# Merging the head of a state-space block (input norm and decay projection) into the block itself, batch by batch

## Chip, cores and metric

One core of one Trainium2 chip. The metric is the device time of one execution in microseconds (us), from the profiler's view of that core; the kernel before took 2779.68 us as the median of three runs. Engines are named as in the profile: PE is TensorE, DVE VectorE, ACT ScalarE, POOL GpSimd, SP the engine that issues the DMAs.

## The reference, cut to what matters

A residual stream x of 2 batches x 512 tokens x 512 channels goes through four blocks; each adds the layer norm of its output to x. Only the first block (a Mamba-2 layer: 128 heads in 8 groups, chunks of 128 tokens) is touched:

```python
xn = _layernorm(x)                                  # the input norm
proj = einsum('bsd,ed->bse', xn, in_proj_w)         # gate, hBC, dt
dt = clip(softplus(dt + dt_bias), 0, 100)
A_cum = cumsum(dt * -exp(A_log))                    # per chunk of 128 tokens, per head
L = exp(segsum(A_dt)); decay_states = exp(A_cum[-1] - A_cum)
Y = Y_diag(C, B, L, hs*dt) + C @ states * exp(A_cum) + hs * D
out = groupnorm(Y * silu(gate)) * norm_w @ out_proj_w.T
x = x + _layernorm(out)
```

The dt projection has 128 outputs, one per head; gate and hBC have 18432 together. The decays are small: 128 heads x 1024 tokens, in four forms by token and two by head.

## The kernel before

`build` (L2292) runs four blocks one after the other; between two blocks all engines meet at a barrier.

1. `constants_block` (L116): POOL makes the identity and the causal mask.
2. A block of SP alone: x (2 MB) is loaded whole and waited for (L2302 to L2306).
3. `norm_block` (L135), as "n0": moments of the 8 token tiles on DVE, the root on ACT (Sqrt) with DVE's reciprocal, normed tiles `xn`, four transposes per tile on PE (L273), ACT's copy to `xT` (L243) and to the rounded high part `xh` (L247), and the low part `xl = xT - xh` on DVE and POOL in turns (L175).
4. `decay_block` (L290): POOL clears `acc`; SP loads the dt weights, bias and A_log; PE projects in plain float32 from `xT` (L361); ACT makes softplus (Abs, Exp, Ln, L380 to L389); DVE clips, multiplies by -exp(A_log) and scans 8 chunks (L407 to L420); SP writes the scanned rows to DRAM in 8 DMAs (L335); PE turns 16 tiles one at a time (L370), ACT copies each (L393); the last decay of every chunk is turned (L373), written to DRAM and read back spread over the partitions (L338, L340); ACT's Exp of all, then 16 DMAs of exp rows and 4 of per-token factors (L346 to L352). SP waits until all have landed, the semaphores are cleared and the engines meet again.
5. `mamba_block` (L427), and the other layers behind it in the same block of engines.

`mamba_block` works through Q = 16 steps q (group x batch). A step projects 8 gate tiles (`gate`, L646 on) and then CT = 10 own tiles (C, B and 8 of hs; `own`). Every tile is `step`: 4 x 3 products of 128x128 by 128x512 (`product`, L107: high x high, high x low, low x high). Its weight item comes by SP into a ring of three, ACT rounds it (`high_part`, L785), POOL makes the rest (`low_part`, L921). A gate tile leaves its bank by ACT's Silu (`gate_out`, L776), an own tile by ACT's first tap (L831), three taps on DVE (`convolve`, L1000), ACT's Silu (L844) and PE's turn (L677). Gate tile j waits for the Silu of tile j-2, own tile n for the convolution of tile n-4. `clipped` and `decays` (L795, L805: 16 Relus and one large Exp) turn the decay rows into L, `mixed` on DVE multiplies them by the scores, `values` (L1028) multiplies hs by dt. In the first step of each group ACT and DVE also split the output weights (`out_high` L812, `out_low` L1061). The order on each engine is written out by hand, and an engine that waits holds all that stands behind it.

At the start of `mamba_block` ACT rounds two items, does the 8 gate tiles with one further item each, and then `clipped(0, 0)` and `decays(0, 0)`, before its first own tile. SP loads three items, the group's constants, four factors (`small_of`), the first 1 MB of decay rows (`rows_of`), further items.

Of the kernel before, what the change touches and what calls it, by code (L numbers as in the profile page):

```python
# [57 lines left out]
class Signal:  # L58


    def __init__(self, sem):
        self.sem, self.base = sem, 0


class Kernel:


    def __init__(self, nc, dram):
        self.nc, self.dram = nc, dram
        self.whole = ExitStack()  # L70
        self.turned_count = 0
        self.sems = []
        self.norm_signals = [Signal(self.sem("norm_" + n)) for n in (
            "x_in", "eps_set", "moments", "root", "inverse", "offset", "shifted", "x_even", "x_odd", "x_out", "stats2",
            "moments2", "root2", "inverse2", "normed", "turned", "moved", "high", "low", "cleared")]

    def sem(self, name):

        self.sems.append(self.nc.alloc_semaphore(name=name))
        return self.sems[-1]  # L80

    def clear(self):

        self.nc.clear_and_free_semaphores(self.sems)
        self.nc.all_engine_barrier()
        self.sems = []
# [29 lines left out]
def constants_block(k):  # L116

    nc = k.nc
    ident_zero, ident_done, mask_one, mask_done = map(k.sem, (
        "ident_zero", "ident_done", "mask_one", "mask_done"))  # L120
    with nc.Block() as block:
        @block.gpsimd
        def _(pool):
            pool.memset(k.ident[:, :], 0.0).then_inc(ident_zero, 1)
            pool.memset(k.causal[:, :], 1.0).then_inc(mask_one, 1)
            pool.wait_ge(ident_zero, 1)
            pool.affine_select(out=k.ident[:, :], in_=k.ident[:, :], compare_op=ALU.not_equal, fill=1.0,
                               base=0, pattern=[[-1, P]], channel_multiplier=1).then_inc(ident_done, 1)

            pool.wait_ge(mask_one, 1)  # L130
            pool.affine_select(out=k.causal[:, :], in_=k.causal[:, :], compare_op=ALU.is_ge, fill=0.0,
                               base=0, pattern=[[1, P]], channel_multiplier=-1).then_inc(mask_done, 1)


def norm_block(k, name, y, x_src, x, out=None, turned=None, split=None, ahead=None, clear=False):  # L135


    nc = k.nc

    (x_in, eps_set, mom, root, inv, offset, shift, x_even, x_odd, x_out, stats2, mom2, root2, inv2, normed, turned_s,  # L140
     moved, high, low, cleared) = k.norm_signals
    from_dram = x_src is not None
    with ExitStack() as ctx:
        sb = lambda n, shape: ctx.enter_context(nc.sbuf_tensor(f"{name}_{n}", shape, F32))
        mv = sb("mv", [P, NT, 2])
        sd = sb("sd", [P, NT])
        rs = sb("rs", [P, NT])
        off = sb("off", [P, NT])
        st2 = sb("st2", [P, NT, 6])
        mv2 = sb("mv2", [P, NT, 2])  # L150
        sd2 = sb("sd2", [P, NT])
        rs2 = sb("rs2", [P, NT])
        eps = sb("eps", [P, 1])
        xn = sb("xn", [P, 2, D])
        res = sb("res", [P, NT, D]) if from_dram and y is not None else x
        pt = [ctx.enter_context(nc.psum_tensor(f"{name}_pt{i}", [P, KD, P], F32)) for i in range(2)]
        block = ctx.enter_context(nc.Block())

        def x_wait(engine, t):

            new = x_odd if t % 2 else x_even
            engine.wait_ge(new.sem, new.base + t // 2 + 1)

        def add(engine, t):
            if from_dram and t < 2:
                engine.wait_ge(x_in.sem, x_in.base + 16)
            engine.wait_ge(shift.sem, shift.base + t + 1)
            engine.tensor_tensor(x[:, t, :], res[:, t, :], y[:, t, :],
                                 ALU.add).then_inc((x_odd if t % 2 else x_even).sem, 1)

        def low_part(engine, t):

            ts = slice(t * P, (t + 1) * P)
            engine.wait_ge(high.sem, high.base + t + 1)
            engine.tensor_tensor(split[1][:, :, ts], turned[:, :, ts], plain(split[0][:, :, ts]),  # L175
                                 ALU.subtract).then_inc(low.sem, 1)

        @block.sync
        def _(sp):
            if from_dram:  # L180
                sp.dma_start(res[:, :, :], x_src.rearrange("(t p) d -> p t d", p=P)).then_inc(x_in.sem, 16)
            if ahead is not None:
                ahead(sp)
            if out is not None:
                for t in range(NT):
                    x_wait(sp, t)
                    sp.dma_start(rows(out, t), x[:, t, :]).then_inc(x_out.sem, 16)
                sp.wait_ge(x_out.sem, x_out.base + 16 * NT)

        @block.vector  # L190
        def _(dve):
            dve.memset(eps[:, :], EPS).then_inc(eps_set.sem, 1)
            if y is not None:
                for t in range(NT):
                    dve.bn_aggr(mv[:, t, :], k.stats[:, t, :]).then_inc(mom.sem, 1)
                dve.wait_ge(root.sem, root.base + 1)
                dve.reciprocal(rs[:, :], sd[:, :]).then_inc(inv.sem, 1)
                dve.wait_ge(inv.sem, inv.base + 1)
                dve.scalar_tensor_tensor(out=off[:, :], in0=mv[:, :, 0], scalar=-1.0, in1=rs[:, :],
                                         op0=ALU.mult, op1=ALU.mult).then_inc(offset.sem, 1)  # L200
            elif from_dram:
                dve.wait_ge(x_in.sem, x_in.base + 16)
            for t in range(NT + 1):
                if y is not None and t % 2 == 0 and t < NT:
                    add(dve, t)
                if turned is not None and t:
                    if y is not None:
                        x_wait(dve, t - 1)
                    dve.bn_stats(st2[:, t - 1, :], x[:, t - 1, :]).then_inc(stats2.sem, 1)
            if turned is not None:  # L210
                for t in range(NT):
                    dve.wait_ge(stats2.sem, stats2.base + t + 1)
                    dve.bn_aggr(mv2[:, t, :], st2[:, t, :]).then_inc(mom2.sem, 1)
                dve.wait_ge(root2.sem, root2.base + 1)
                dve.reciprocal(rs2[:, :], sd2[:, :]).then_inc(inv2.sem, 1)
                dve.wait_ge(inv2.sem, inv2.base + 1)
                for t in range(NT):
                    if t >= 2:
                        dve.wait_ge(turned_s.sem, turned_s.base + t - 1)
                    dve.tensor_scalar(xn[:, t % 2, :], x[:, t, :], mv2[:, t, 0:1], rs2[:, t:t + 1],  # L220
                                      ALU.subtract, ALU.mult).then_inc(normed.sem, 1)
                    if split is not None and t >= 4 and t % 2 == 0:
                        low_part(dve, t - 4)
                if split is not None:
                    for t in range(NT - 4, NT, 2):
                        low_part(dve, t)

        @block.scalar
        def _(act):
            act.wait_ge(eps_set.sem, eps_set.base + 1)  # L230
            if y is not None:
                act.wait_ge(mom.sem, mom.base + NT)
                act.activation(sd[:, :], mv[:, :, 1], ACT.Sqrt, bias=eps[:, 0:1]).then_inc(root.sem, 1)
                act.wait_ge(offset.sem, offset.base + 1)
                for t in range(NT):
                    act.activation(y[:, t, :], y[:, t, :], ACT.Identity, bias=off[:, t:t + 1],
                                   scale=rs[:, t:t + 1]).then_inc(shift.sem, 1)
            if turned is not None:
                act.wait_ge(mom2.sem, mom2.base + NT)
                act.activation(sd2[:, :], mv2[:, :, 1], ACT.Sqrt, bias=eps[:, 0:1]).then_inc(root2.sem, 1)  # L240
                for t in range(NT):
                    act.wait_ge(turned_s.sem, turned_s.base + t + 1)
                    act.activation(turned[:, :, t * P:(t + 1) * P], pt[t % 2][:, :, :],  # L243
                                   ACT.Copy).then_inc(moved.sem, 1)
# [6 lines left out]
        def _(pool):  # L251
            if y is not None:
                for t in range(1, NT, 2):
                    add(pool, t)
# [2137 lines left out]
```

## Time and profile before

| what | us |
|---|---|
| median of three runs (2779.07 to 2779.86) | 2779.68 |
| the profiled execution, by its own time | 2772.47 |
| its span, first to last instruction | 2770.6 |
| outside the span | 1.9 |
| PE, DVE, ACT, POOL busy in the span | 2567.4, 2022.5, 1764.8, 1066.6 |
| mean granted clock of PE, as a share of 2.4 GHz | 0.973 |

All times of rows are microseconds from the first instruction of the profiled execution. It ran 7.2 us under the median; a difference worked out in it is put onto the median. "Busy" does not mean useful: matmuls are pipelined and their ends modelled. A share over the whole span says little of a change at its beginning; the stretch from 0 to about 171 us is the one to look at.

### The profile page before, as it was taken

The page shows a single profiled execution, that of the slowest core. Times are in us where ns is not written, and L with a number is a line of the kernel's source. Part 1 is how long each engine was busy: PE and PEld are TensorE (multiplying, and loading weights), DVE is VectorE, ACT ScalarE, POOL GpSimd, SP SyncE. Part 2 cuts the span into 40 slices and gives each one's busy share as a digit, 9 for nine tenths or more (in the row PEclk, how much of TensorE's full clock was granted, in tenths as well). Part 3 has the DMA queues.
Part 4 walks back from the last instruction along what each step waited for, and adds up shares of the span by engine and source line. Part 5 has one row for each costly group of instructions (what it writes and reads, how often), then busy time and mean ns, then how long its engine had stood idle before and what let it go on. Part 6 is the DMA issues. An engine that isn't in the chain of part 4 may idle for free.

```text
span 2770.6 us, 37920 instructions
## 1 busy us (share of the span) xinstructions
PE 2567.4 (93%) x13348; PEld 2054.1 (74%) x13348; DVE 2022.5 (73%) x2867; ACT 1764.8 (64%) x3561; POOL 1066.6 (38%) x711
## 2 busy tenths in 40 slices
PE   3699999999999999999999996799989999999996
PEld 1477777877877777777777775688768888888874
DVE  3187787787787777778778777654477887787777
ACT  3476685686676676677667666799445555555554
POOL 1265465456456546546536643100321111101102
PEclk7799999999999999999999998899999999999998
DMA  1442342343343343334333432443101111001000
GB/s 51 139 137 92 119 132 95 118 152 93 108 139 98 114 136 97 123 124 117 122 105 113 122 116 91 119 115 92 48 23 39 39 39 39 16 23 39 16 1 31
DMA packets 168618, 244.59 MB, mean 88 GB/s; under 512 B 47720, under 2 KB 115440, under 8 KB 158064
## 3 DMA queue, kind: packets, MB, share of 16 engines
q1 hardware_dynamic: 168432, 242.18, 28.2%
q8 instruction: 108, 1.77, 0.3%
q14 instruction: 78, 0.64, 0.1%
HBM read 236.89 MB, written 5.25 MB: 87 GB/s over the span
## 4 chain that ended last, share of the span: by engine, by line
PE 73%; DVE 13%; issue 4%; POOL 3%; ACT 3%; DMA 0%; DVEq 0%; SPq 0%; POOLq 0%; ACTq 0%
PE mb L111 11%; PE mb L113 11%; PE mb L112 11%; PE bank L111 7%; PE bank L113 7%; PE bank L112 7%; PE pair L1870 3%; PE mb L735 3%; DVE tmp L1000 2%; PE mb L747 2%; PE mb L757 2%; POOL uT L943 2%; DVE hs L1028 2%; PE bank L1881 2%; PE mb L677 1%
## 5 line engine op out<-in xcount | busy, mean ns | idle before, releaser
L921 POOL TENSOR_TENSOR in_wl<-ring,in_wh 128x512 fp32r<-128x512 f32 x288 | 424.2, 1474 | 612.2 <-ACT in_wh L785 611.5
L111 PE MATMUL mb<-xh,in_wh 128*128 128x512 f32 x1152 | 478.9, 416 | 34.9 <-POOL in_wl L921 33.2
L1000 DVE SCALAR_TENSOR_TENSOR tmp<-mb,cw,tmp 128x511 f32<-128x511 f32 (+2 forms) x480 | 357.5, 747 | 180.3 <-ACT tmp L831 168.5
L112 PE MATMUL mb<-xl,in_wh 128*128 128x512 f32 x1152 | 456.6, 396 | 0.0
L113 PE MATMUL mb<-xh,in_wl 128*128 128x512 f32 x1152 | 456.5, 396 | 0.0
L795 ACT ACTIVATE mix<-mix,msmall 128x128 f32<-128x128 f32 x1024 | 306.1, 388 | 45.0 <-DMA mix<-decay_rows 44.9
L831 ACT ACTIVATE tmp<-mb,cw 128x512 f32<-128x512 f32 x160 | 124.6, 779 | 269.6 <-PE mb L113 269.6
L111 PEld LDWEIGHTS mb<-xh,in_wh 128*128 128x128 f32 x1152 | 218.2, 189 | 89.4 <-issue 46.9
L113 PEld LDWEIGHTS mb<-xh,in_wl 128*128 128x128 f32 x1152 | 217.4, 189 | 52.0
L112 PEld LDWEIGHTS mb<-xl,in_wh 128*128 128x128 f32 x1152 | 218.2, 189 | 46.4 <-issue 3.6
L2157 ACT ACTIVATE sc<-sc,nb 128x256 f32<-128x256 f32 (+1 forms) x256 | 120.2, 471 | 160.6 <-DVE nb L1998 160.6
L1703 POOL TENSOR_TENSOR wl<-wqkv,wh 128x512 fp32r<-128x512 f32 x48 | 62.5, 1316 | 406.4 <-ACT wh L2124 406.4
L111 PE MATMUL mb<-m_woh,m_uh 128*128 128x512 f32 x512 | 209.4, 409 | 0.0
L943 POOL TENSOR_SCALAR uT<-uT,skip 128x512 f32<-128x512 f32 x128 | 204.0, 1596 | 0.8 <-PE mb L677 0.8
L112 PE MATMUL mb<-m_wol,m_uh 128*128 128x512 f32 x512 | 203.7, 398 | 0.0
L113 PE MATMUL mb<-m_woh,m_ul 128*128 128x512 f32 x512 | 203.6, 398 | 0.0
L785 ACT ACTIVATE in_wh<-ring 128x512 fp32r<-128x512 f32 x288 | 178.3, 619 | 17.4 <-DMA ring<-in_w_in 17.4
L111 PE MATMUL bank<-xh,wh 128*128 128x512 f32 x384 | 161.9, 422 | 0.0
L113 PE MATMUL bank<-xh,wl 128*128 128x512 f32 x384 | 152.1, 396 | 0.0
L112 PE MATMUL bank<-xl,wh 128*128 128x512 f32 x384 | 151.8, 395 | 0.0
L1016 DVE TENSOR_TENSOR mix<-mix,BTt 128x2048 f32<-128x2048 f32 x64 | 146.4, 2288 | 5.3 <-ACT mix L805 4.7
L1526 ACT ACTIVATE z<-z 128x768 f32<-128x768 f32 x196 | 147.1, 835 | 0.0
(237 smaller groups left out, 5999.7 us busy)
## 6 DMA issues: line engine op xcount, KB each, us to landing
ring<-in_w_in SPq DMA_DIRECT2D x288, 256.0 KB, 3.9
mix<-decay_rows SPq DMA_DIRECT2D x64, 1024.0 KB, 5.6
tmp<-exp_rows SPq DMA_DIRECT2D x96, 256.0 KB, 3.9
wraw<-in_w_out SPq DMA_DIRECT2D x64, 256.0 KB, 4.2
wqkv<-in_w_qkv SPq DMA_DIRECT2D x8, 1536.0 KB, 6.5
q<-in_codes SPq DMA_DIRECT2D x14, 768.0 KB, 6.8
am<-in_scales SPq DMA_DIRECT2D x28, 384.0 KB, 5.1
wo<-in_w_o SPq DMA_DIRECT2D x8, 1024.0 KB, 4.7
```

The lines of the kernel that those rows point to most:

```text
L111: pe.matmul(out, lh, rh, start=start, stop=False)
L112: pe.matmul(out, lh, rl, start=False, stop=False)
L113: return pe.matmul(out, ll, rh, start=False, stop=stop)
L785: act.activation(wh[:, it % 2, :], ring[:, it % RING, :], ACT.Copy).then_inc(w_high, 1)
L795: last = act.activation(mix[:, n % 2, h, :], mix[:, n % 2, h, :], ACT.Relu, bias=small[:, q % 2, AC, c, h:h + 1], scale=-1.0)
L831: act.activation(tmp[:, n % TMP, :], step_bank[n % 4][:, :], ACT.Identity, bias=cw[:, n, TAPS:TAPS + 1], scale=cw[:, n, TAPS - 1:TAPS]).th ...
L921: pool.tensor_tensor(wl[:, it % 2, :], ring[:, it % RING, :], plain(wh[:, it % 2, :]), ALU.subtract).then_inc(w_low, 1)
L943: pool.tensor_scalar(uT[:, j, :], uT[:, j, :], skip[:, q // B % 2, 2 * j:2 * j + 1], None, ALU.mult).then_inc(skipped, 1)
L1000: ins = dve.scalar_tensor_tensor(out=tmp[:, n % TMP, a:], in0=step_bank[n % 4][:, 0:512 - a], scalar=cw[:, n, TAPS - 1 - a:TAPS - a], in1= ...
L1016: dve.tensor_tensor(mix[:, n % 2, :, :], mix[:, n % 2, :, :], BTt[:, chunk(c)].unsqueeze(1).broadcast_to([P, GH, P]), ALU.mult).then_inc(m ...
L1526: act.activation(z[e][:, cols], q[e][:, cols] if i == 0 else z[e][:, cols], ACT.Prelu, bias=shift, scale=scale, alpha=bend).then_inc(bent, 1)
L2157: last = act.activation(sc[:, s % 2, h, w], sc[:, s % 2, h, w], ACT.Exp, bias=nb[:, s % 2, h:h + 1], scale=SCALE, accum_out=sm[:, s % 2, h ...
```

## The change

The constants, the load of x, the input norm and the decay work are no blocks any more. They are issued inside `mamba_block`, each batch of 512 tokens (4 tiles) by itself, between the gate tiles and own tiles of step 0, with one counting semaphore per engine (`head_steps` lists the order of the increments; DV, AC_, PT, PL are its counts). Every barrier ahead of the block goes.

- x is loaded into `acc` in two halves of 1 MB. The root is POOL's power -0.5 (`x_root`). The transposes' bank is rounded by ACT straight to `xh` and DVE subtracts it straight into `xl`; `xT` is gone.
- The dt weights are split as the others (`wdh`, `wdl`) and the projection is 12 products per batch (`dt_project`).
- Scratch lies in parts of `sgT`, `state`, `hs`, `woh` and `wol` that step 0 does not need yet. `gate_out(1, j)` therefore waits for the decays' DMAs.
- ACT issues the DMAs that write the decays: 7 per batch in place of 28 for both on SP (plus the two of the last decay). The rows lie by chunk and head in DRAM; the blocks read back are of the same size.
- The last decay is spread over the partitions by one product with a matrix whose last row is one (`spread_last`).
- `clipped(0, 0)` and `decays(0, 0)` move from behind the gates to the last own tile of step 0; `small_of(0)` and the first two `rows_of` on SP to the own tile 4.
- `acc` is not cleared; group 0 writes it instead of adding.

```diff
-        constants_block(k)
-        ... the block that loads x, norm_block(k, "n0", ...), decay_block(k, xT, x), k.clear()
+        # inside mamba_block
 SP:
-        for it in range(3):
-            item(it)
+        x_batch(0, x0_in)
+        item(0)
+        item(1)
+        sp.dma_start(wdt..., dr["w_dt"]); dt_bias; a_log
+        item(2)
+        x_batch(1, x1_in)
         group_of(0)
-        small_of(0)
-        rows_of(0, 0)
...
 PE:
+        for t in range(BT_):
+            x_turn(t)
+        dt_project(0)
         for j in range(GT):
             gate(0, j)
+            if j == 1:
+                x_turn(4)
+                x_turn(5)
+            if j == 2:
+                turn_decays(0)
+            if j == 3:
+                spread_last(0)
+            if j == 4:
+                x_turn(6)
+                x_turn(7)
+        dt_project(1)
         for q in range(Q):
             for n in range(CT):
                 own(q, n)
+                if q == 0 and n == 4:
+                    turn_decays(1)
+                if q == 0 and n == 6:
+                    spread_last(1)
...
 ACT:
         high_part(0)
         high_part(1)
+        act.wait_ge(dt_in, 48)
+        act.activation(a_neg, a_log, ACT.Exp)
+        act.activation(wdh, wdt, ACT.Copy)
+        for t in range(BT_):
+            x_high(t)
+        soft_plus(0)        # Identity, Abs, Exp, Ln
         for j in range(GT):
             gate_out(0, j)
             high_part(j + 2)
-        clipped(0, 0)
-        decays(0, 0)
+            if j == 2:
+                by_token(0)     # DMA of rows, Exp, two copies, four DMAs
+                x_high(4)
+                x_high(5)
+            if j == 4:
+                x_high(6)
+                x_high(7)
+                last_ones(0)    # two Exps, two DMAs
         ... in step 0, behind the Silu of own tile n - 1:
+                if q == 0:
+                    if n == 1:
+                        soft_plus(1)
+                    if n == 4:
+                        by_token(1)
+                    if n == 6:
+                        last_ones(1)
+                    if n == 9:
+                        clipped(0, 0)
+                        decays(0, 0)
...
 POOL:
+        identity, last_row, causal mask
         low_part(0)
         low_part(1)
+        x_root(0)
+        wdl = wdt - wdh
         for it in range(2, GT + 2):
             low_part(it)
+            if it == 3:
+                x_root(1)
...
 DVE:
+        dve.memset(one, 1.0)
+        dve.wait_ge(h_act, AC_["a_exp", 0])
+        dve.tensor_scalar(a_neg, a_neg, -1.0, None, ALU.mult)
+        x_moments(0)
+        x_tiles(0)          # norm 0, 1, 2, low 0, norm 3, low 1, 2, 3
+        decay_scan(0)       # softplus, clip, times a_neg, 4 scans
+        x_moments(1)
+        x_tiles(1)
+        left(0)
         for q in range(Q):
             for n in range(CT):
                 convolve(q, n)
+                if q == 0:
+                    if n == 2:
+                        decay_scan(1)
+                    if n == 6:
+                        left(1)
...
+            if q < B:
+                dve.tensor_scalar(acc[:, r, :], out_bank[:, :], rr[:, r:r + 1], None, ALU.mult)
+                return
```

The waits that matter below: `x_turn(t)` waits for norm t and, from t = 2 on, for low t-2 (two banks); `x_norm(t)` for the root of its batch and turn t-2; `dt_project(b)` for the last low part of its batch; `soft_plus(b)` for that projection; `turn_decays(b)` for the scans; `by_token(b)` for the turns; `spread_last(b)` for `by_token`; `left(b)` for ACT's Exp of the spread decay.

## Rows read from the trace of the kernel before

**Rows 1.** The page: the chain that ended last, share of the span by engine.
```profile
PE 73%; DVE 13%; issue 4%; POOL 3%; ACT 3%; DMA 0%; DVEq 0%; SPq 0%; POOLq 0%; ACTq 0%
```
**Rows 2.** Windows: length, busy time (instructions) of each engine, PE's clock, DMA.
```profile
0.00:84.00 84.00, 22.20 (x65) 11.85 (x65) 21.07 (x44) 26.61 (x47) 10.89 (x13) 0.72 0.24 72
...
89.50:115.20 25.70, 25.70 (x97) 19.83 (x98) 0.00 (x0) 8.22 (x15) 10.12 (x8) 0.88 0.58 177
115.20:158.00 42.80, 36.09 (x166) 28.75 (x165) 27.74 (x40) 31.39 (x57) 23.65 (x17) 0.92 0.30 89
```
**Rows 3.** Chain of waits from 0 to 130 us: start, length, what.
```profile
90.26 0.43 PE mb L112
...
114.96 0.24 PE mb L113
...
116.34 4.68 ACT mix L795 x16
...
124.14 0.76 ACT tmp L831
...
125.50 1.28 POOL in_wl L921
```
**Rows 4.** Timeline from 0 to 70 us: start, length, engine, line, operation.
```profile
0.78 0.20 POOL L124 MEMSET ident<- 128x128 f32 x1 [0.29 <-POOLq L2381]
...
2.09 0.45 SPq L2305 DMA_DIRECT2D x<-in_x  x1
11.20 4.84 DVE L209 BATCH_NORM_STATS2 n_st<-x 128x6 f32<-128x512 f32 x8
...
19.14 5.09 PE L273 MATMUL n_pt<-ident,n_xn 128*128 128x128 f32 x20 [19.14 <-DVE n_xn L220]
...
49.55 1.22 DVE L407 SCALAR_TENSOR_TENSOR dt_dt<-dt_v,dt_va 128x1024 f32<-128x1024 f32 x1 [18.00 <-ACT dt_va L389]
...
52.46 2.63 DVE L420 TENSOR_TENSOR_SCAN dt_ac<-dt_ones,dt_ad 128x128 f32<-128x128 f32 x8
```
**Rows 5.** Page, DMA issues: KB each, median us from issue to landing.
```profile
x<-in_x SPq DMA_DIRECT2D x1, 2048.0 KB, 8.6
...
decay_small<-small SPq DMA_DIRECT2D x3, 512.0 KB, 4.4
...
decay_small<-ac_tok SPq DMA_DIRECT2D x1, 512.0 KB, 2.8
...
a_log<-in_a_log SPq DMA_DIRECT2D x1, 0.5 KB, 2.3
```
**Rows 6.** Groups by line and form: busy us, mean ns | idle before.
```profile
L380 ACT ACTIVATE dt_v<-pd,dt_bias 128x512 f32<-128x512 f32 x2 | 1.4, 688 | 12.5 <-PE pd L361 12.5
...
L389 ACT ACT_TABLE_LOAD x1 | 1.3, 1283 | 0.0
...
L1329 POOL TENSOR_TENSOR n_rs<-n_var,minus_half 128x4 f32<-128x4 f32 x2 | 2.4, 1194 | 13.5 <-DVE n_var L1272 13.5
```
**Rows 7.** Timeline of SP, 54 to 91 us: start and length of DMA issues.
```profile
55.12 3.65 SPq L335 DMA_DIRECT2D decay_rows<-dt_ac  x8
...
65.03 11.02 SPq L346 DMA_DIRECT2D exp_rows<-dt_v  x16
76.09 0.45 SPq L348 DMA_DIRECT2D decay_small<-ac_tok  x1
...
83.94 2.22 SPq L523 DMA_DIRECT2D ring<-in_w_in  x3
```
**Rows 8.** Windows around the stall at 121 us; PE's clock is the third figure from the end.
```profile
122.00:123.00 1.00, 0.00 (x0) 0.00 (x0) 0.00 (x0) 0.99 (x2) 0.00 (x0) 0.94 0.00 0
...
129.00:130.00 1.00, 1.00 (x4) 0.76 (x4) 0.94 (x2) 0.00 (x0) 0.00 (x0) 0.64 0.88 225
```
**Rows 9.** Timeline of ACT and DVE at the end of step 0's own tiles.
```profile
157.37 0.63 ACT L844 ACTIVATE uT<-tmp 128x512 f32<-128x512 f32 x1 [1.49 <-DVE tmp L1000]
...
157.85 0.74 DVE L1061 SCALAR_TENSOR_TENSOR m_wol<-wraw,normw,m_woh 128x512 fp32r<-128x512 f32 x1
...
161.04 1.28 DVE L1028 TENSOR_TENSOR hs<-mb,msmall 128x512 f32<-128x512 f32 x2
```

More of the change, by code:

```diff
@@ L70, in __init__ @@
         self.whole = ExitStack()
[L71 to L75, printed above, removed]
-    def sem(self, name):
[L79 to L86, printed above, removed]
+    def sem(self, name):
+        return self.nc.alloc_semaphore(name=name)
     def keep(self, name, shape, dt=F32):
@@ L135, in norm_block @@
[L135 to L244, printed above, removed]
-                    if split is not None:
-                        act.wait_ge(moved.sem, moved.base + t + 1)
-                        act.activation(split[0][:, :, t * P:(t + 1) * P], turned[:, :, t * P:(t + 1) * P],
-                                       ACT.Copy).then_inc(high.sem, 1)
-        @block.gpsimd
[L251 to L254, printed above, removed]
-            if clear:
-                pool.wait_ge(x_even.sem, x_even.base + NT // 2)
-                pool.wait_ge(x_odd.sem, x_odd.base + NT // 2)
-                pool.memset(y[:, :, :], 0.0).then_inc(cleared.sem, 1)
-            if split is not None:
-                for t in range(1, NT, 2):
-                    low_part(pool, t)
-        @block.tensor
-        def _(pe):
-            if turned is None:
-                return
-            for t in range(NT):
-                pe.wait_ge(normed.sem, normed.base + t + 1)
-                if t >= 2:
-                    pe.wait_ge(moved.sem, moved.base + t - 1)
-                for c in range(KD):
-                    last = pe.transpose(pt[t % 2][:, c, :], xn[:, t % 2, c * P:(c + 1) * P], k.ident[:, :])
-                last.then_inc(turned_s.sem, 1)
-    counts = {eps_set: 1}
-    if from_dram:
-        counts[x_in] = 16
-    if y is not None:
-        counts |= {mom: NT, root: 1, inv: 1, offset: 1, shift: NT, x_even: NT // 2, x_odd: NT // 2}
-    if out is not None:
-        counts[x_out] = 16 * NT
-    if turned is not None:
-        counts |= {stats2: NT, mom2: NT, root2: 1, inv2: 1, normed: NT, turned_s: NT, moved: NT}
-    if split is not None:
-        counts |= {high: NT, low: NT}
-    for signal, count in counts.items():
-        signal.base += count
@@ L815, in _, with last_ones @@
+        def last_ones(b):
+            act.wait_ge(h_pe, PT["last", b])
+            act.activation(eal, bank[7][:, :], ACT.Exp).then_inc(h_act, 1)
+            act.wait_ge(h_dve, DV["left", b])
+            act.activation(dec, dec, ACT.Exp).then_inc(h_act, 1)
+            act.wait_ge(h_act, AC_["exp_left", b])
+            small_out_of(EAL, b, eal)
+            small_out_of(DEC, b, dec)
         high_part(0)
         high_part(1)
+        act.wait_ge(dt_in, 48)
+        act.activation(a_neg, a_log, ACT.Exp).then_inc(h_act, 1)
@@ L1085, in _, with x_moments @@
         dve.memset(k.half[:, :], -0.5).then_inc(set_s, 1)
+        def x_moments(b):
+            ts = range(b * BT_, (b + 1) * BT_)
+            dve.wait_ge(x1_in if b else x0_in, 16)
+            for t in ts:
+                dve.bn_stats(n1.st[:, t, :], acc[:, t, :]).then_inc(h_dve, 1)
+            for t in ts:
+                dve.wait_ge(h_dve, DV["moments", t])
+                dve.bn_aggr(n1.mv[:, t, :], n1.st[:, t, :]).then_inc(h_dve, 1)
+            dve.wait_ge(h_dve, DV["mean", ts[-1]])
+            dve.tensor_scalar(n1.var[:, ts[0]:ts[-1] + 1], n1.mv[:, ts[0]:ts[-1] + 1, 1], EPS, None,
+                              ALU.add).then_inc(h_dve, 1)
```

373 lines of the change are left out of this document (200 added, 173 removed).

## The prediction, made before the changed kernel was run

> **What bounds the kernel now.** I read the chain of waits first: over the span 73% of it is PE [rows 1], so a saving counts only where PE waits. The windows show where that is: in the first 84 us PE is busy 22.2 us, and no step of the block has begun; from 89.5 us the eight gate tiles run without a gap (25.7 of 25.7 us), and the stretch to 158.0 holds step 0's own tiles, 36.1 of 42.8 us [rows 2]. So the change works on 89.5 us of head and on two stretches, of 25.7 and 42.8 us, into which the head's work moves. From step 1 on nothing changes that the trace shows to matter: the blocks read from DRAM keep their size, and an add that becomes a multiplication is one DVE instruction either way. I therefore lay the new order out by hand up to one mark, DVE's pair of hs products behind the first mixing (161.04 us [rows 9]); what the mark gains is the forecast. All marks "at t" below are mine.
>
> **Prices.** A tile step is 12 products of 0.24 us, 2.8 us; at the low clock of 1.2 GHz 0.43 each, 5.1 us [rows 3]. An activation on 512 columns is 0.6 to 0.7 us, a table load 1.28, POOL's power on 4 columns 1.2 [rows 6], a low part 1.3 [rows 3]. The first five transposed tiles took 5.1 us [rows 4]: 1.0 each, 1.15 with the waits. The scan chain for one batch is half of 2.63 plus half of three operations, the first of them 1.22 [rows 4]: 2.9 us. A low clock lasts: with PE idle from 121 us the clock fell within 122 to 123, and with products from 126.9 it rose inside 129 to 130 [rows 3, 8], so about 2.9 us of products at half speed, 1.3 us lost, after each longer gap. No DMA issued by ACT is in this trace. SP's issues of the same writes cost 0.46 (rows), 0.69 (exp rows), 0.45 us (factors) [rows 7]. I take these as ACT's; the lower end is nothing, the upper the time to landing, 2.8 us [rows 5]. The nearest row is SP's, since it is the same transfer.
>
> **Head.** SP starts at 0.8, where POOL's first memset stands [rows 4]. The 2 MB of x landed after 8.6 us [rows 5]; half of it I put at 6.0, so 6.8. But DVE first waits for ACT's Exp of A_log, and that for three DMAs behind x and two items: issued by 3.9 (0.45 for x [rows 4], 0.74 an item [rows 7]), 2.3 us if alone [rows 5], 8.5 when queued. With a table load (1.28) DVE begins at 10.5. Moments of four tiles are half of 4.84 [rows 4] and 0.4 for the means, the power 1.2: 14.6; first normed tile at 15.2. Two banks of turn, ACT's high, DVE's low take 2.5 us a tile, twice, and the odd tiles lie one turn behind: 21.4. The projection, with the clock low for its first 2.9 us, takes 4.4: the first gate product at 25.8 against 89.5, **-63.7**. Ends: 3.6 better (DMAs not queued, full clock), 5 worse (x does not land ahead of what is issued behind it).
>
> **Gates.** Gates 0 and 1 end at 31.4. Then PE stands at turn 4: ACT's softplus (three activations, a load, Ln) ends at 29.9, DVE's scans 32.8, moments and root 36.9, norm 37.5. At the low clock two turns (2.3) and gate 2 (4.1) end at 43.9, turning the decays (0.9) and gate 3 at 47.6. ACT meanwhile does Silu 2 and an item (45.1), one DMA, a load, Exp and two copies (48.7), four DMAs (2.3 us) to 51.0, two high parts to 52.2, a load, Silu 3 and item 5 to 54.5. PE: the spread product after 48.7, gate 4 to 52.5, turns 6 and 7 to 54.7, gate 5 when POOL has low part 5: 55.8 to 58.6. ACT: Silu 4, item 6, two high parts (56.8), load and Exp (58.7), DVE's subtraction and a second Exp (60.0), two DMAs (60.9), a load, Silu 5, item 7 (63.3). So gate 7 starts at 64.6 behind gate 6 (61.4), ends at 68.1 with part of it at the low clock, and the second projection at 70.9. From 25.8 that is 45.1 for 25.7: **+19.4**.
>
> **Own tiles.** Before, this stretch opened with 7.8 us on ACT, Relus, load and Exp (116.3 to 124.1 [rows 3]); they now stand at tile 9. Tiles 0 and 1 end at 76.5. ACT: tap, item, Silu 78.4; softplus 83.6; tap, item, load, Silu 86.7. PE has done tiles 2 and 3 and stands at the turn until then; tile 4 at the low clock ends at 91.4. ACT to 93.9, the second by-token part (5.8) to 99.7, tile 5 with a load to 102.8, tile 6 to 104.6, the second pair of Exps and two DMAs (4.2) to 108.8, tile 7 with a load to 112.6. Tile 9 on PE: 113.1 to 116.6. Tap, item and Silu 8 to 118.4, the 7.8 us, the fourth output weight (0.7) to 127.0; DVE's low part of it 0.7 [rows 9], mask and mixing 2.6: the mark at 130.4. From 70.9 that is 59.5, for 45.8 before (115.2 to 161.04): **+13.7**.
>
> The edits that cost nothing: SP's reads of 2 MB of decay rows stand ahead of item 5 and wait for ACT's writes; both are covered while PE stands at 82 to 87, and if they weren't, their 6 us would hold item 5. The gates of step 1 wait for the last decay DMA, issued near 109 and landed (2.8 us [rows 5]) well before 129. The memset of `acc` and the clear of semaphores lay inside the 63.7.
>
> **Sum.** -63.7 + 19.4 + 13.7 = **-30.6 us**. The profiled execution ran 2772.5 and would run 2741.9; on the median of 2779.7, 7.2 us higher, 2749.1. What is late next is ACT: PE's remaining gaps (about 23 us) all end on it or on what it feeds.
>
> One rule speaks against this. No row shows ACT standing still around a load: the one of the softplus has 0.0 us of idle ahead of it [rows 6]. The Trainium skill ("ScalarE: Activation LUTs", "What ACT_TABLE_LOAD costs") puts a drain of some 1.38 us beside the 1.28 of the load, at every switch of set; by that the thirteen added loads on the path (two in the head, four among the gates, seven among the own tiles) would cost 17.9 us more and the sum would be -12.7.
>
> **Rivals.**
> - *Slower: ACT's DMAs hold ACT.* If each issue keeps ACT until its data has landed (2.8 to 4.4 us [rows 5]; I take 3.6) instead of 0.52 on the mean, 14 of them cost 43 us more: -30.6 + 43 = +12.5, 2792 us. It ends above no change from 3.1 us an issue on. For it: unobserved here, and writes to DRAM. Against: SP issued three items in 2.2 us [rows 7], with none landed yet. 4%.
> - *No gain: the clock stays low* from the head to the mark, since PE works in pieces there. 20 steps cost 2.33 us more each, 46.6; 6.3 are in my sum and about 8 vanish in PE's gaps: +32, 2781 us. Against: the rise inside 129 to 130 came within three microseconds of dense products [rows 8]. 4%.
> - *Loads cost double.* If ACT has to run empty for as long again at each of the thirteen loads that the change puts on the path, 13 x 1.28 = 16.6: 2765.7 us. Against: the 0.0 us [rows 6]. 5%.
> - *Better cover.* ACT's DMAs cost ACT nothing (-7.3) and the clock never falls (-6.3): 2735.5 us. For: the rows of issues are of SP, which computes nothing beside them [rows 7]. 10%.
> - That the head doesn't shorten, because x lands late, changes only the 5 us above; the barriers do go, so the change does what it says.
>
> **How the numbers follow.** The forecast has 77%, the rivals 10, 5, 4 and 4. The forecast's own range takes the ends of the head (-3.6, +5), of the clock (-6.3, +5) and of ACT's DMAs (-7.3, and +6.7 at 1 us each): together about 10 each way, 2739 to 2759. To hold 8 in 10 with the better cover and the doubled loads I give 2735 to 2767. A measurement here tells 0.2% (5.6 us) from no change. Faster takes the forecast, better cover and doubled loads, 0.92; the low clock is the same, 0.04; the held ACT is slower, 0.04.
>
> **What would show it.** Right: first gate product near 26 us; PE gaps ahead of turn 4 (about 6 us), gate 7 (3 us) and the turn of tile 1 (near 82 to 87 us); DVE's hs pair of step 0 near 130 us; ACT's issues 0.4 to 0.7 us; step 1 and all later steps as long as before. Wrong: a first gate beyond 31, gaps on ACT around loads, an issue on ACT above 1 us, the clock low for most of 26 to 130 us, a step after the first of other length.

## The result, and the profile after

The changed kernel took 2746.8 us on the median of four runs (2741.33 to 2750.08), against 2779.77 us for the kernel before in the same job (2779.07 to 2784.1): a ratio of 0.9882, 95% interval 0.9862 to 0.9901. That is 27.5 to 38.4 us less, and the forecast of 30.6 us less lies inside. The profiled execution took 2747.84 us, its span 2746.0 us. Of all executions of the changed kernel and its variants below one, in part 8, ran in a slow state (3204.3 us at a granted clock of 0.748), and it is left out there.

The first view is the windows, cut at the three marks of the sum. Columns: length, busy time (instructions) of PE, PE's weight loads, DVE, ACT and POOL, PE's clock, DMA share, GB/s.

```profile
0.00:26.56 26.56, 9.18 (x29) 6.98 (x30) 8.88 (x22) 5.66 (x9) 6.12 (x13) 1.00 0.44 140
26.56:71.05 44.49, 33.27 (x136) 25.55 (x134) 12.09 (x25) 23.97 (x35) 11.37 (x9) 0.88 0.29 89
71.05:129.94 58.89, 40.08 (x184) 31.38 (x182) 35.45 (x51) 45.93 (x73) 22.39 (x17) 0.93 0.39 123
```

Set against [rows 2]: the first gate product, at 89.5 us before, stands at 26.56. The gates with what now runs among them take 44.49 us instead of 25.7, and the own tiles up to DVE's hs pair take 58.89 us instead of 45.84. The sum is -62.94 + 18.79 + 13.05 = -31.1 us at the mark; the forecast was -63.7 + 19.4 + 13.7 = -30.6.

The second view is the timeline of the same execution, 0 to 62 us: start, length, engine, line, operation, and in brackets the idle time before it and what ended that.

```profile
9.39 0.20 ACT L665 ACTIVATE state<-state 128x1 f32<-128x1 f32 x1 [0.73 <-DMA state<-in_a_log]
...
9.69 2.46 DVE L988 BATCH_NORM_STATS2 n_st<-x 128x6 f32<-128x512 f32 x4
...
15.31 1.97 PE L444 MATMUL mb<-ident,hs 128*128 128x128 f32 x8 [15.31 <-DVE hs L1001]
...
21.49 0.80 PE L92 MATMUL mb<-xh,m_woh 128*128 128x512 f32 x1 [1.41 <-DVE xl L1007]
...
26.56 0.40 PE L92 MATMUL mb<-xh,in_wh 128*128 128x512 f32 x1
...
28.14 0.63 ACT L624 ACTIVATE sgT<-sgT 128x512 f32<-128x512 f32 x1
...
28.79 1.28 ACT L627 ACT_TABLE_LOAD   x1
...
30.09 0.72 ACT L627 ACTIVATE sgT<-sgT,state 128x512 f32<-128x512 f32 x1
...
34.88 2.44 DVE L988 BATCH_NORM_STATS2 n_st<-x 128x6 f32<-128x512 f32 x4
...
39.54 1.97 PE L444 MATMUL mb<-ident,hs 128*128 128x128 f32 x8 [7.21 <-DVE hs L1001]
...
45.33 0.41 ACTq L636 DMA_DIRECT2D row_decays<-sgT  x1
...
45.74 0.62 ACT L578 ACTIVATE in_wh<-ring 128x512 fp32r<-128x512 f32 x1
...
49.30 1.33 ACTq L647 DMA_DIRECT2D exp_rows<-sgT  x2
50.67 1.13 ACTq L630 DMA_DIRECT2D decay_small<-sgT  x2
51.84 1.09 ACT L611 ACTIVATE xh<-mb 128x512 fp32r<-128x512 f32 x2 [2.57 <-issue]
```

Three things are to be seen. The head is set by the DMA of A_log: ACT waits for it until 9.39, and DVE's moments stand behind that Exp although nothing in them needs it. ACT passes through a table load without a stop: Exp ends at 28.77, the load runs 28.79 to 30.07, Ln starts at 30.09. And ACT's own DMAs stop it only where they have to wait for its own results: the four issues from 49.30, which stand behind a wait for the two copies, cost it 2.57 us, while the one at 45.33 runs during the Silu and costs nothing: the item behind it starts at 45.74, 0.50 after the Silu's start, as it does at 32.12 and 32.62 with no issue between.

The third view is the waits of PE from 73 to 131 us (total, times, longest), which holds the remainder of the own tiles.

```profile
PE mb L405 <- ACT uT L703: 14.4, 3, 8.5
PE mb L405 <- ACT BTt L703: 4.0, 1, 4.0
```

The 4.0 is the softplus of batch 1 ahead of the turn of tile 1, foretold for 82 to 87 and found at 83.10 to 87.06. The 8.5 is the wait ahead of the last turn, while ACT does the Relus and the Exp of step 0.

So the mark came as forecast, but between the two profiled executions the span fell by only 24.6 us (2770.6 to 2746.0). These are two single executions: the one before ran 7.2 us under its median and the one after 1.0 over its own, and the medians lie 33.0 us apart, more than the mark gained. The 6.5 us that the profiles lack lie behind the mark. I count a step from POOL's first product of hs and the last decays in it to the first one in the next step: from the first to the last of these, 15 steps later, the profiled execution before took 1520.19 us and the one after 1524.61, 4.4 more; the tail behind it took 1087.95 and 1090.03, 2.1 more. Of the 4.4, step 1 alone has 1.47: 101.92 us against 100.45. The next view shows why: the timeline of the changed kernel around the mark.

```profile
118.10 4.77 ACT L588 ACTIVATE mix<-mix,msmall 128x128 f32<-128x128 f32 x16
...
128.70 1.11 PE L405 MATMUL mb<-ident,uT 128*128 128x128 f32 x4 [8.46 <-ACT uT L703]
...
129.94 1.28 DVE L921 TENSOR_TENSOR hs<-mb,msmall 128x512 f32<-128x512 f32 x2
...
131.36 2.28 POOL L799 TENSOR_TENSOR tmp<-hs,msmall 128x1024 f32<-128x1024 f32 x1 [0.20 <-DVE hs L921]
...
133.86 1.97 PE L536 MATMUL mb<-mix,hs 128*64 128x128 f32 x32
...
135.87 0.33 SPq L244 DMA_DIRECT2D mix<-row_decays  x1
...
136.72 1.13 SPq L297 DMA_DIRECT2D wraw<-in_w_out  x2
...
143.12 1.36 ACT L605 ACTIVATE m_woh<-wraw,normw 128x512 fp32r<-128x512 f32 x2 [3.16 <-DMA wraw<-in_w_out]
```

The same place in the kernel before, in its timeline:

```profile
162.46 2.28 POOL L930 TENSOR_TENSOR tmp<-hs,msmall 128x1024 f32<-128x1024 f32 x1 [0.19 <-DVE hs L1028]
162.46 1.97 PE L747 MATMUL mb<-mix,hs 128*64 128x128 f32 x32 [0.33 <-DVE hs L1028]
...
164.46 0.33 SPq L532 DMA_DIRECT2D mix<-decay_rows  x1
...
165.81 0.98 SPq L580 DMA_DIRECT2D wraw<-in_w_out  x2
...
172.30 1.34 ACT L812 ACTIVATE m_woh<-wraw,normw 128x512 fp32r<-128x512 f32 x2 [1.23 <-DMA wraw<-in_w_out]
```

POOL's product is the zero of both. After the 8.46 us of idle time, PE begins gate 1 of step 1 at the low clock (its granted clock is 0.50 from 128.7 to 131.4), and the diagonal products (`mix` by hs) begin 2.50 us after POOL's product, where they began with it before. SP's read of the next decay rows waits for them, and the last two output weights stand behind that read on SP's queue: 5.36 us after POOL's product, against 3.35 before. ACT then waits 3.16 us for them instead of 1.23.

### The profile page after: what moved, and what is told of

Its sections match the earlier page's. It is cut to its first block, busy times and chain, and to the rows that moved or that the text cites. A ratio compares the mean times of both kernels' runs of the same rounds, so it can differ in the third digit from the quotient of the medians.

```text
span 2746.0 us, 37903 instructions
## 1 busy us (share of the span) xinstructions
PE 2567.3 (93%) x13359; PEld 2058.6 (75%) x13359; DVE 2028.6 (74%) x2875; ACT 1770.2 (64%) x3555; POOL 1052.5 (38%) x710
## 4 chain that ended last, share of the span: by engine, by line
PE 74%; DVE 13%; ACT 4%; issue 4%; POOL 3%; DMA 1%; ACTq 0%; SPq 0%; DVEq 0%; POOLq 0%
PE mb L92 11%; PE mb L94 11%; PE mb L93 11%; PE bank L92 8%; PE bank L94 8%; PE bank L93 8%; PE pair L1846 3%; PE mb L524 3%; PE mb L536 2%; DVE tmp L893 2%; PE mb L546 2%; PE bank L1857 2%; DVE hs L921 2%; POOL uT L812 2%; PE mb L405 1%
```

## The experiments

Each is read by the mark, DVE's hs pair (129.94 in the changed kernel), and by the distance from the first turn to it (15.31 to 129.94, 114.63 us), since the head shifts from one execution to the next. That distance still holds the projection, whose low clock ended sooner in some executions than in others; from the first gate product (26.56) to the mark it is 103.38 us. Each mark is that of one profiled execution. By total time no single edit (parts 2 to 7) is apart from the changed kernel: their intervals overlap.

**1. The changed kernel again**, no edit.

> The changed kernel once more, unaltered. Up to DVE's pair of hs products behind the first mixing the profile gained 31.1 us (161.04 before, 129.94 after), but over the whole span only 24.6 us; the steps 1 to 15 (100.4 to 102.8 us each) and the rest took 6.5 us more than before. If that is scatter of the later steps from one execution to another, the mark comes again at 129.9 +- 0.3 us and the lengths of steps 1 to 3 (101.9, 102.4, 102.8) change. If the change itself makes the first steps longer, steps 1 to 3 are 101.9 or more again.

2744.46 us (2740.51 to 2749.44), ratio 0.9869 (0.9846 to 0.9892). The mark stands at 131.20, outside the 129.9 +- 0.3 expected, but the first turn at 16.94: the distance is 114.26, and from the first gate product 103.30. The 1.6 us come from one transfer, as the timeline of this run shows:

```profile
11.02 0.20 ACT L665 ACTIVATE state<-state 128x1 f32<-128x1 f32 x1 [1.91 <-DMA state<-in_a_log]
```

Step 1 took 102.02 us again; steps 2 and 3 took 101.30 and 100.67, where the first profile had 102.35 and 102.77. So the longer step 1 comes back, and the length of the others scatters: steps 2 to 14 took 100.4 to 101.7 us in the profile before and 100.4 to 102.8 in the first one after.

**2. The 14 decay writes on SP.**

```diff
-            act.dma_start(dr["row_decays"]...
...
+        def token_write(b):
+            sp.wait_ge(h_act, AC_["dt_by_token", b])
...
+            sp.dma_start(dr["exp_rows"]...
```

> The 14 DMAs that write the decays are issued by SP, not by ACT; nothing else is changed. If their issues stand on ACT's path as the prediction has it (7.3 us), or as the trace of after shows them (2.5 us between the second copy and the next high part, 0.9 us behind the second Exp, twice: 6.8 us), the mark comes 6 to 7 us earlier, near 123.5. If the issues are covered by PE's own work, the mark stays within 1 us of 129.9. If SP's queue gets late by them, the weight items of the own tiles land late and the mark is later than 130.

2738.9 us (2734.08 to 2741.62), ratio 0.9847 (0.9829 to 0.9865). The mark is at 124.88, 5.1 us earlier, where 6 to 7 were expected; it is 109.08 us from the first turn, 5.55 less, and 98.55 from the first gate product, 4.8 less. In its timeline the issues are the same length, but ACT no longer stands behind them:

```profile
48.53 1.09 ACT L644 ACTIVATE xh<-mb 128x512 fp32r<-128x512 f32 x2
48.67 1.33 SPq L315 DMA_DIRECT2D exp_rows<-sgT  x2
...
50.05 1.10 SPq L304 DMA_DIRECT2D decay_small<-sgT  x2
```

In the changed kernel ACT's queue was held for 2.57 and 2.52 us by the four issues of each batch and for 0.88 and 0.89 us by the last two, 6.9 us in all; 4.8 to 5.5 of these were on the path. The Trainium skill ("DMA: Bandwidth & Descriptors", "Issuing engines are not separate DMA queues") says that issuing from another engine saves only the time that its sequencer takes to start the transfer. The runs agree: the gain of 4.8 to 5.5 us lies within the 6.9 us of issues.

**3. Batch 1's moments, root and first two norms ahead of batch 0's scans**, on DVE and POOL.

```diff
         x_tiles(0)
-        decay_scan(0)
         x_moments(1)
-        x_tiles(1)
+        x_norm(4)
+        x_norm(5)
+        decay_scan(0)
+        x_norm(6)
...
```

> The second batch's moments, root and first two normed tiles are moved on DVE and POOL ahead of the first batch's scans, into the 9.4 us in which DVE waits for the softplus. If PE's gap ahead of turn 4 (7.2 us after, 6.1 predicted) is set by that chain alone, it shrinks to what gate 2 needs of ACT's Silu 0 and POOL's low part 2 (34.6 us), gate 2 starts near 34.7 in place of 41.5, the clock stays at 2.4 GHz, and the mark comes 7 to 8 us earlier. If ACT is what bounds the gates, Silu 2 still comes earlier by the same time; if the gain is given back at the next wait for ACT, the mark moves by less than 3 us.

2739.61 us (2736.2 to 2748.79), ratio 0.9857 (0.9833 to 0.988). The mark is at 122.21, 7.7 us earlier, 106.56 from the first turn, 8.1 less, and 96.15 from the first gate product, 7.2 less. Turn 4 waits for nothing any more, and two tiles turn in 1.04 us at full clock instead of 1.97:

```profile
31.66 1.04 PE L444 MATMUL mb<-ident,hs 128*128 128x128 f32 x8
32.08 2.40 DVE L1036 TENSOR_TENSOR_SCAN sgT<-state,sgT 128x128 f32<-128x128 f32 x4
```

So the gap of 7.21 us was not a matter of how long softplus and scans take: it was the order on DVE, which put the moments of batch 1 behind scans that wait for ACT. The 7.21 us were not won whole. Gate 2 now waits 1.64 us for POOL's low part and starts at 34.34 (34.7 expected), and 1.6 us came back because the turns and gate 2 run at full clock: from the start of turn 4 to the turning of the decays, without that wait, it is 3.9 us instead of 5.5.

**4. The wait for the Exp of A_log behind the first four tiles**, and POOL's root ahead of its two low parts.

```diff
-        dve.wait_ge(h_act, AC_["a_exp", 0])
-        dve.tensor_scalar(a_neg, a_neg, -1.0, None, ALU.mult)
         x_moments(0)
         x_tiles(0)
+        dve.wait_ge(h_act, AC_["a_exp", 0])
+        dve.tensor_scalar(a_neg, a_neg, -1.0, None, ALU.mult)
...
 POOL:
+        x_root(0)
         low_part(0)
         low_part(1)
-        x_root(0)
```

> DVE's wait for ACT's Exp of A_log is moved behind the first four tiles, and the root stands ahead of the first two low parts on POOL. If that wait (the moments began at 9.69, predicted 10.5) is what sets the head, the moments begin when the first half of x has landed, 6.3 to 6.8 us, and the first gate product and the mark come 2.5 to 3.3 us earlier. If x itself lands only near 9.5, nothing moves.

2743.22 us (2740.06 to 2745.8), ratio 0.9864 (0.9846 to 0.9881). The moments begin at 6.15, with the first half of x:

```profile
6.15 2.47 DVE L988 BATCH_NORM_STATS2 n_st<-x 128x6 f32<-128x512 f32 x4 [5.01 <-DMA x<-in_x]
...
11.85 1.12 PE L444 MATMUL mb<-ident,hs 128*128 128x128 f32 x4 [11.85 <-DVE hs L1001]
```

The first turn comes 3.46 us earlier (11.85), the mark 3.6 us (126.34); the distance between them is unchanged (114.49). The head was on the path in full, one for one.

**5. The second pair of Exps at tile 9**, beside the Exp of step 0, which saves two table loads.

```diff
-                    if n == 6:
-                        last_ones(1)
                     if n == 9:
+                        last_ones(1)
                         clipped(0, 0)
...
 DVE:
-                    if n == 6:
+                    if n == 9:
                         left(1)
```

> The second batch's last pair of Exps (and DVE's subtraction) moves from own tile 6 to own tile 9, where the large Exp of the decays follows with the same table: one load of Exp and one of Silu fewer, 2.56 us. If ACT alone bounds the own tiles, the mark comes about 2.6 us earlier than with the changed kernel (129.9 and 131.2 in its two profiles; measured from PE's first turn, 114.6 and 114.3 us). If PE and DVE bound tiles 7 to 9 once ACT is free there (3.2 to 3.5 us a tile), only some 1 us is left. If a load stood for more than its 1.28 us, as a drain would make it, more than 4 us are gained.

2746.44 us (two runs), ratio 0.9895 (0.9878 to 0.9912). The mark is at 130.73, 115.02 from the first turn and 104.40 from the first gate product: no gain, 0.4 to 1.0 us later if anything. Each of the three expectations named a gain, and none came. So this run tells nothing of a drain either. The timeline tells where the saving went:

```profile
107.64 0.78 ACT L690 ACTIVATE tmp<-mb,cw 128x512 f32<-128x512 f32 x1 [2.77 <-PE mb L94]
...
118.59 0.63 ACT L657 ACTIVATE sgT<-sgT 128x512 f32<-128x512 f32 x1 [0.76 <-DVE sgT L1045]
...
120.16 4.78 ACT L588 ACTIVATE mix<-mix,msmall 128x128 f32<-128x128 f32 x16 [0.94 <-ACT sgT L657]
```

At tiles 7 to 9 ACT now waits for PE (2.77, 0.80 and 0.80 us): what was moved away there had been hidden behind PE's products. At tile 9 it is not hidden, and it takes its two waits with it, 0.76 for DVE's subtraction and 0.94 for the two DMA issues. So the run prices a place, not a load.

**6. 32 products into an unused bank ahead of the last turn of step 0.** Nothing reads them; all else is computed.

```diff
                     turn(q, CT - 2)
+                    if q == 0:
+                        filler(out_bank, 32, DV["left", 1])
                     turn(q, CT - 1)
```

> 32 products that nothing reads (7.5 us at 2.4 GHz) are put into PE's gap of 8.5 us ahead of the last turn of step 0; nothing else is changed. Step 1 took 101.9, 102.0, 102.2, 103.0 and 102.9 us in five profiles of changed kernels and 100.4 before. If its 1.5 us and more are lost because gate 1 of step 1 runs at the low clock after that gap (so that the diagonal products begin 2.5 us behind the mark, with the third MB of decay rows and the output weights 6 and 7 late behind them), they begin within 0.5 us of the mark and step 1 takes 100.4 to 101 us; the mark stays. If step 1 is long for another reason (the other place of the decays in DRAM, the first add that became a multiplication), it stays at 101.9 or more.

2745.21 us (two runs), ratio 0.989 (0.9873 to 0.9907). Step 1 takes 100.65 us, as in the kernel before (100.45). Its timeline:

```profile
120.03 7.53 PE L440 MATMUL mb<-xh 128*128 128x512 f32 x32
128.75 0.66 PE L405 MATMUL mb<-ident,uT 128*128 128x128 f32 x4 [1.19 <-ACT uT L711]
...
131.41 2.28 POOL L807 TENSOR_TENSOR tmp<-hs,msmall 128x1024 f32<-128x1024 f32 x1 [0.19 <-DVE hs L929]
...
135.22 0.99 SPq L297 DMA_DIRECT2D wraw<-in_w_out  x2
...
141.73 1.39 ACT L613 ACTIVATE m_woh<-wraw,normw 128x512 fp32r<-128x512 f32 x2 [1.88 <-DMA wraw<-in_w_out]
```

With PE busy until 1.19 us before the turn, the turn takes 0.66 instead of 1.11, the diagonal products begin 0.94 us after POOL's product instead of 2.50 (0.5 was expected), SP issues the weights 3.81 us after POOL's product instead of 5.36, and ACT's wait falls from 3.16 to 1.88. The clock behind the idle stretch is what step 1 lost by. The mark itself (129.99) does not move: ACT's Exp sets it.

**7. Products that nothing reads in two earlier gaps**, 30 ahead of turn 4 and 15 behind own tile 3.

```diff
             if j == 1:
+                filler(bank[2], 30)
                 x_turn(4)
...
                 own(q, n)
+                if q == 0 and n == 3:
+                    filler(bank[4], 15)
```

> 30 products that nothing reads (7.0 us) fill PE's gap ahead of turn 4, and 15 (3.5 us) that ahead of the turn behind own tile 3. This prices the low clock, for which the prediction charged 1.0 and 1.3 us at the first and 1.3 us at the second place. If it is lost time at both, turns 4 and 5 take 1.0 in place of 1.97, gate 2 2.8 in place of 3.7 and own tile 4 2.8 in place of 4.4 us, and the mark comes 3 to 3.5 us earlier. If ACT and DVE hide it at the second place (the scan of the second batch holds tile 3's convolution to 93 us), the mark comes 1.9 to 2.2 us earlier. If the clock doesn't stay high, nothing moves.

2743.09 us (two runs), ratio 0.9883 (0.9866 to 0.99). The mark is at 128.12, 1.8 us earlier, and 113.01 from the first turn, 1.6 less. The timeline at the two places:

```profile
32.59 6.98 PE L440 MATMUL mb<-xh 128*128 128x512 f32 x30
39.62 1.11 PE L450 MATMUL mb<-ident,hs 128*128 128x128 f32 x8
...
89.28 0.66 PE L472 MATMUL mb<-ident,sgT 128*128 128x128 f32 x4 [0.40 <-DVE sgT L1046]
```

At turn 4 two tiles turn in 1.11 us instead of 1.97, and the turning of the decays comes at 43.36 instead of 45.04: 1.7 us. At own tile 4 the products are faster too, but PE then waits 0.40 us for DVE's scan of batch 1, and at the next turn ahead of which PE waits for ACT (101.32, in the changed kernel 103.14) the gain is no more than 1.8 us again: that low clock was mostly hidden. So of the low clock in these two gaps some 1.7 us were on the path.

**8. Parts 2, 3, 4, 5 and 6 together.** The 32 products are read by nothing.

> The changed kernel with SP issuing the decays' DMAs, the second batch's moments ahead of the first scans, the wait for Exp of A_log behind the first tiles, the merged Exps and the filler ahead of the last turn. If these gains add up (5.4, 7.9, 2.6 to 3.6, 1 to 2.6 and 1.5 us by the marks and step 1), it is 18 to 21 us below the changed kernel, near 2726 us. If they share a bound (PE's own 70 us of products in the stretch, or ACT), it is 10 us or less below, 2735 us or more.

2729.18 us (five runs, 2723.48 to 2730.98), ratio 0.9828 (0.9815 to 0.984). The mark is at 112.60, 17.3 us earlier, a little short of the 18 to 21 expected. Step 1 nevertheless took 103.06 us, and the timeline shows why:

```profile
101.51 7.56 PE L473 MATMUL mb<-xh 128*128 128x512 f32 x32 [0.65 <-DVE sgT L1070]
...
111.37 0.66 PE L438 MATMUL mb<-ident,uT 128*128 128x128 f32 x4 [2.29 <-ACT uT L729]
```

The later Exps lengthened the wait, the filler ended 2.29 us ahead of the turn, and the products behind it ran at the low clock again. Hence two last runs, without part 5.

**9. Parts 2, 3 and 4 together**: the three edits above, and nothing that nobody reads.

> The changed kernel with the three moves that each gained alone: the 14 decay writes issued by SP, batch 1's moments, root and first two norms ahead of batch 0's scans, and the wait for the Exp of A_log behind the first four normed tiles. Nothing of the computation is left out or added. Theory 1 (the three lie one behind another on the path to the mark, DVE's first pair of hs products): the mark falls by the sum of the single gains, 5.1 + 7.9 + 3.6 = 16.6 to 17.9 us, to 113.5 to 114.8 us, and the span by as much less what step 1 gives back, so about 2730 to 2733 on the median. Rival: the second and the third overlap (both let ACT and DVE reach batch 1 earlier), the mark falls by no more than 12 us, to 119. Step 1 is near 102 to 103 us under either, since PE's idle stretch ahead of the last turn stays.

2726.98 us (2723.59 to 2727.94) against 2781.83 for the kernel before in that job, ratio 0.9796 (0.9779 to 0.9813): faster than both kernels, its interval apart from that of the changed kernel. The mark is at 114.97, 14.97 us earlier. The single gains had been 5.1, 7.7 and 3.6, 16.4 together, so the mark misses the first theory's 113.5 to 114.8 by 0.2 us and is well past the rival's 12 us. The median is below the 2730 to 2733 expected. From the first gate product the distance is 91.67 us, 11.7 less, where parts 2, 3 and 4 had won 4.8, 7.2 and 0.3: counted there, the gains add up to within 0.7 us. Step 1 took 102.34 us, as expected.

**10. The same with the filler of part 6**, its products read by nothing.

> As the three moves together, with 32 products that nothing reads put ahead of the last turn of step 0, as in the filler run alone and without the later Exps (which, in the run of all parts, let the filler end 2.3 us before the turn). Theory: PE is then busy until the last turn, gate 1 of step 1 runs at full clock, the diagonal products of step 1 begin within 1.2 us of the mark and step 1 takes 100.4 to 101.0 us instead of 102 to 103; the mark itself stands within 1.5 us of the same kernel without the filler. Rival: step 1's length follows how early the mark comes (the rows and weights from DRAM are late whatever the clock is): it stays at 102 to 103 us.

2727.42 us (2724.36 to 2728.74), ratio 0.9798 (0.978 to 0.9815). Step 1 took 100.43 us: the theory of the clock holds a second time, and the rival, that step 1 suffers from an earlier mark, falls. Of the eleven profiles after the change, the nine without a filler that lasts until 1.2 us before the turn have 101.92 to 103.06 us in step 1, and the two with one have 100.65 and 100.43 (the run of all parts counts among the nine, with its idle 2.29 us). The total shows nothing of these 1.9 us; the scatter of the later steps is as large.

The mark, at 113.60, is 1.37 us earlier than without the filler, though the filler comes after most of the difference. The windows of the two runs show it: the 4.5 us behind a gap of 2.1 us among the gates, first without the filler at the mark,

```profile
51.50:56.00 4.50, 4.50 (x14) 3.58 (x15) 0.00 (x0) 0.28 (x1) 1.09 (x1) 0.67 0.35 117
```

then with it:

```profile
52.15:56.65 4.50, 4.50 (x20) 3.65 (x21) 0.00 (x0) 1.12 (x2) 1.34 (x2) 1.00 0.42 117
```

The same code had the same gap (2.11 and 2.10 us), and the clock fell behind it in one execution and not in the other: 14 products in 4.5 us against 20. From the end of this gap to the turn of tile 1 it is 23.23 and 21.66 us, 1.6 us apart. It does not follow that this is what the three moves lacked: the profile of part 2 had the same gap with eight slow products (0.43 us apart) behind it, and the changed kernel had eight behind its gap of 1.85 us, so the single gains were counted with such a stretch too.

What stays open: the three moves' profile is 21.3 us shorter than the changed kernel's, and 15.0 of it is the mark. The rest lies in the 15 steps (1520.53 against 1524.61) and in the tail (1087.8 against 1090.0), which the edits do not touch. I take it for the scatter of the first experiment, but no run settles it.

## Why the prediction was right, and where it was not

**The head** (-63.7, measured -62.94). Its makeup held: DVE begins behind the Exp of A_log (9.69, forecast 10.5), first turn at 15.31, projection from 21.49 (21.4). That the middle came so near is in part luck. The table load charged behind A_log had run at 0.79, before ACT waited for anything, while A_log came later than the 8.5 put for it (9.39). And the first normed tile was done 5.6 us after the moments began, not 4.7: its norm took 1.48 us, beside a subtraction on POOL, where the others took 0.55. The projection took 5.07 us instead of 4.4. It was charged as slow for its first 2.9 us, but its products stand 0.43 us apart up to 25.92, the start of the eleventh of twelve; the window's clock figure, 1.00, does not show this.

**The gates** (+19.4, measured +18.79). The gaps stood where they were put, but not in their sizes. Ahead of turn 4 it was 7.21 us for the 6 foretold: softplus ended at 30.81 instead of 29.9, and the scan chain, a term that was mis-sized, took 4.1 us instead of 2.9. One of its four scans took 1.43 us, beside a low part on POOL, and the others 0.40; in the kernel before, with POOL idle, all eight took 0.40 to 0.43. Gate 7 began at 65.40 (64.6), but its gap was 1.19 us instead of 3, with 1.85 ahead of gate 5 instead of 1.1.

**Own tiles** (+13.7, measured +13.05). The gap ahead of the turn of tile 1 and the 7.8 us of Relus, load and Exp stood as forecast, and the mark at 129.94 (130.4).

**ACT's DMAs** (charged 7.3 us). Their size was near: 6.9 us as they hold ACT's queue, 4.8 to 5.5 by the experiment that moved them. The slower rival is out: the issues took 0.4 to 0.7 us each and ACT went on, with their data landing 2.2 to 2.3 us later.

**The loads.** At 1.28 us each the three stretches come out to within 0.8 us, and ACT goes from Exp to load to Ln with 0.02 us between. The rival of the doubled loads is out. The Trainium skill ("ScalarE: Activation LUTs", "What ACT_TABLE_LOAD costs") gives the load 1283 ns and a drain of about 1.38 us beside it at every switch of set. The trace agrees on the load; of the loads that switch between functions up to the mark (28.79 to 126.72) none has idle time of the drain's size beside it (the largest, 0.88 us ahead of 61.51, holds two DMA issues), and the -12.7 worked out with the drain is not what came.

**The low clock** (charged 6.3 us). The rival in which it lasts from head to mark is out: the granted clock is 0.88 and 0.93 in the two stretches. What the charge was made of was not exact: 1.7 us of it were on the path in the two gaps that were filled, and the projection lost 0.7 us more than charged.

**What failed** is the step that opened the prediction: "From step 1 on nothing changes that the trace shows to matter", and with it "step 1 and all later steps as long as before". Step 1 is 1.5 us longer in the profile, and 1.5 to 2.6 longer in all nine without a late filler. I had counted the 7.8 us of Relus, load and Exp as a delay of the mark, and had charged low clock only for gaps ahead of it. The idle PE ahead of the last turn makes the products behind the mark slow too, and their lateness reaches SP's queue and ACT's output weights. Two runs with PE kept busy ahead of that turn brought step 1 back (100.65 and 100.43). The cost is too small to move the forecast out of its range, but the rule that the mark's gain is the span's gain was wrong by it.

**What was late next** was half right. The prediction put all of PE's gaps, some 23 us, on ACT or what it feeds. They are 30.0 us between the first gate and the mark (11.2 up to 73 us, 18.8 from there). The largest of the first part, 7.21, ends on DVE's norm, and a new order on DVE and POOL's root removed it, at the price of 1.64 us for a low part.

## What to carry to other kernels

When a stage is folded into the next, look first at the in-order queues that it joins: here a wait for one small transfer at the head of DVE's queue (3.6 us), scans ahead of independent moments (7.7) and DMA issues on the busy engine (5.1) cost 15.0 us together at the mark, and all three were mended by order or by another queue, without a line of new work. A saving counted at a mark is the span's only if the stages behind the mark start in the same state, TensorE's clock included. Moving work next to a like table saves loads only if the place it leaves was bound by ACT, and the place that it joins has cover.

## What was not expected of the hardware

Steps of the same code differ by 1 to 2 us from one execution to the next (steps 2 to 14, 100.2 to 103.0 us), so that one profile of a whole run cannot tell an effect of 2 us; a distance between marks can (103.38 and 103.30 us in two profiles of the same kernel). The transfer of A_log, 0.5 KB, let ACT go on at 9.39 us in one execution and at 11.02 in another. A DMA issue on ACT's queue runs beside an activation that it need not wait for (0.41 us at 45.33, during the Silu of tile 2), and holds ACT where it waits for ACT's own result (2.57 us at 49.30). Behind a gap of 2.1 us the clock fell in one execution and held in another; in the changed kernel itself it held behind a gap of 2.88 us (103.14), and in part 1, the same kernel again, eight products behind the same gap stood 0.43 us apart. And a DVE instruction that ran beside a subtraction on POOL took about 1 us longer in two places (1.48 instead of 0.55 us for a norm, 1.43 instead of 0.40 for a scan); no run moved that work, so POOL is the likely cause and not a shown one.
